# Graph network kernel: index rows moved as 96 rows and the last two rows in 16 pieces

## What was changed

The loads of src and dst, and the stores of the three code tables and of the permuted dst, went as one transfer of 97 or 98 rows (and, for the loads, one of the last, shorter row). They now go as one transfer of 96 rows. In the loads each of the two rows left follows as a transfer of its own, cut into 16 pieces; in the stores the two rows go together, as 2 x 8 pieces, and so does the padding behind each code table. The counts that the engines wait for are raised to match; one assertion is added.

```diff
--- before.py
+++ after.py
@@ -57,7 +57,7 @@
     EPAD = NC * CH
     TP_ = NC // CPP
     assert NS % UN == 0 and UN % S1 == 0 and UN % (4 * RQ) == 0 and 0 < TAIL <= P and (E - (NS - 1) * SC) % CPP == 0 and NC % CPP == 0
-    assert NS * SC == EPAD and 2 * TP_ == NS and (NCH - H2) % U2 == 0 and NBL > SB and E - FULL * CH > 0 and (E - FULL * CH) % CPP == 0 and 2 * W <= D and NS % 4 == 0
+    assert NS * SC == EPAD and 2 * TP_ == NS and (NCH - H2) % U2 == 0 and NBL > SB and E - FULL * CH > 0 and (E - FULL * CH) % CPP == 0 and 2 * W <= D and TP_ % 16 == 2 and NS % 4 == 0
     UG = -(-NB // 4)
     LAST = N - (NB - 1) * P
 
@@ -249,11 +249,18 @@
         def _(sp):
 
             LR = E - (TP_ - 1) * RE
+            TM = TP_ // 16 * 16
+
+            def load_words(t, flat, done):
+                sp.dma_start(t[0:TM, :], flat[0:TM * RE].rearrange("(a b) -> a b", b=RE)).then_inc(done, 16)
+                for r in range(TM, TP_):
+                    n = RE if r < TP_ - 1 else LR
+                    sp.dma_start(t[r:r + 1, 0:n].rearrange("a (k e) -> a k e", k=16),
+                                 flat[r * RE:r * RE + n].rearrange("(a k e) -> a k e", a=1, k=16)).then_inc(done, 16)
+
             sp.wait_ge(s_init, 1)
-            sp.dma_start(src_raw[0:TP_ - 1, :], src[0:(TP_ - 1) * RE].rearrange("(a b) -> a b", b=RE)).then_inc(s_sall, 16)
-            sp.dma_start(src_raw[TP_ - 1:TP_, 0:LR], src[(TP_ - 1) * RE:E].rearrange("(a b) -> a b", b=LR)).then_inc(s_sall, 16)
-            sp.dma_start(dst_raw[0:TP_ - 1, :], dst[0:(TP_ - 1) * RE].rearrange("(a b) -> a b", b=RE)).then_inc(s_dall, 16)
-            sp.dma_start(dst_raw[TP_ - 1:TP_, 0:LR], dst[(TP_ - 1) * RE:E].rearrange("(a b) -> a b", b=LR)).then_inc(s_dall, 16)
+            load_words(src_raw, src, s_sall)
+            load_words(dst_raw, dst, s_dall)
             sp.wait_ge(s_x, 16)
             sp.dma_start(x1v[:, 0:NB - 1, :], x[0:(NB - 1) * P, :].rearrange("(b p) d -> p b d", p=P)).then_inc(s_x, 16)
             sp.dma_start(x1v[0:LAST, NB - 1, :], x[(NB - 1) * P:N, :]).then_inc(s_x, 16)
@@ -265,8 +272,9 @@
 
             def put_codes(r, t, n):
                 sp.wait_ge(s_codes, n)
-                sp.dma_start(codes_dram[r, 0:EPAD].rearrange("(p e) -> p e", e=RE), t[:, :]).then_inc(s_coded, 16)
-                sp.dma_start(codes_dram[r, EPAD:EPAD + 4 * SC].rearrange("(p e) -> p e", e=RE), t[0:2, :]).then_inc(s_coded, 16)
+                sp.dma_start(codes_dram[r, 0:TM * RE].rearrange("(p e) -> p e", e=RE), t[0:TM, :]).then_inc(s_coded, 16)
+                for at, rows_ in ((TM * RE, t[TM:TP_, :]), (EPAD, t[0:2, :])):
+                    sp.dma_start(codes_dram[r, at:at + 2 * RE].rearrange("(p k e) -> p k e", p=2, k=8), rows_.rearrange("p (k e) -> p k e", k=8)).then_inc(s_coded, 16)
 
             put_codes(1, row_a, 1)
             put_codes(2, row_b, 2)
@@ -308,7 +316,7 @@
                         sp.wait_ge(b_done, pair0 + (2 * (g - RQ) + 2 + (0 if i is None else i * (UN // 2))))
                     load_rows(g + (0 if i is None else i * (UN // 4)), g % RQ)
 
-            sp.wait_ge(s_coded, 96)
+            sp.wait_ge(s_coded, 144)
             sp.wait_ge(s_free, 1)
             sp.wait_ge(s_max, 1)
             with sp.Fori(0, sp.value_load(visits[0:1, 7 * NC:7 * NC + 1], min_val=1, max_val=300)):
@@ -336,8 +344,9 @@
                 sp.dma_start(dst_b[b % SB], dst_turned[b * S2 * CH:(b + 1) * S2 * CH].rearrange("(a e) -> a e", a=1).broadcast_to([2 * GN, S2 * CH])).then_inc(ld2[b % SB], 16)
 
             sp.wait_ge(s_dstt, 1)
-            sp.dma_start(dst_turned.rearrange("(p e) -> p e", e=RE), dst_perm).then_inc(s_dsts, 16)
-            sp.wait_ge(s_dsts, 16)
+            sp.dma_start(dst_turned[0:TM * RE].rearrange("(p e) -> p e", e=RE), dst_perm[0:TM, :]).then_inc(s_dsts, 16)
+            sp.dma_start(dst_turned[TM * RE:EPAD].rearrange("(p k e) -> p k e", p=2, k=8), dst_perm[TM:TP_, :].rearrange("p (k e) -> p k e", k=8)).then_inc(s_dsts, 16)
+            sp.wait_ge(s_dsts, 32)
             sp.wait_ge(s_foldc, -(-NB // 3))
             for b in range(SB):
                 load_chunks(b)
@@ -391,7 +400,7 @@
             pool.wait_ge(s_const, 7)
             pool.memset(acc, 0.0).then_inc(s_acc0, 1)
             pool.memset(ones[:, :], 1.0)
-            pool.wait_ge(s_coded, 96)
+            pool.wait_ge(s_coded, 144)
             pool.wait_ge(s_rel, 1)
             pool.memset(present, 0.0).then_inc(s_pres0, 1)
 
@@ -492,7 +501,7 @@
             def lanes_first(t, h=2):
                 return t.rearrange("r (h j p) -> r h j p", h=2 * h, j=CPP)
 
-            dve.wait_ge(s_sall, 32)
+            dve.wait_ge(s_sall, 48)
             link(dve.tensor_scalar(lo_a, src_raw, 4, 7, ALU.logical_shift_right, ALU.bitwise_and))
             link(dve.tensor_scalar(lo_b, src_raw, 15, None, ALU.bitwise_and))
             link(dve.tensor_scalar(lanes_first(row_a), split(lo_a), -4.0, None, ALU.add))
@@ -506,7 +515,7 @@
             link(dve.tensor_tensor(row_q, row_q, sq_a, ALU.add))
             dve.sem_inc(s_codes, 1)
 
-            dve.wait_ge(s_dall, 32)
+            dve.wait_ge(s_dall, 48)
             link(dve.tensor_copy(dst_all, dst_raw))
             link(dve.tensor_scalar(dst_low, dst_all, 0.0, float(NPAD), ALU.is_lt, ALU.mult))
             link(dve.tensor_tensor(dst_low, dst_low, dst_all, ALU.add))
@@ -680,7 +689,7 @@
             accv = sums.rearrange("p (b e) -> p b e", e=EW)
             sum_q, sum_e, deg = accv[:, :, 0:D], accv[:, :, D:D2], accv[:, :, D2:EW]
             link(dve.tensor_scalar(sum_e, sum_e, 1e-6, None, ALU.add))
-            dve.wait_ge(s_dsts, 16)
+            dve.wait_ge(s_dsts, 32)
             link(dve.reciprocal(tmpv[:, :, :], sum_e))
             link(dve.tensor_tensor(tmpv[:, :, :], tmpv[:, :, :], sum_q, ALU.mult))
             link(dve.tensor_scalar(deg, deg, 0.5, None, ALU.is_gt))
```

## The computation

```python
_o = argsort(dst);  src, dst = src[_o], dst[_o]          # 200000 edges, sorted by dst
edge_attr: (200000, 2, 64) float32;  x: (6250, 64) float32

def L0(z, e, src, dst):                                   # z = x
    zmax = max(z, axis=-1);  e0, e1 = e[:, 0, :], e[:, 1, :]
    q = 0.95 * zmax[src] * e1 + e0
    sum_q, sum_ac = segment_sum(q, dst), segment_sum(e1, dst)
    z_new = 0.2 * z + 0.8 * sum_q / (sum_ac + 1e-06)
    return where(deg > 0, z_new, z)

def L1(x, Wq, Wk, Wv, Wout, src, dst):                    # 4 heads of 64
    Q, K, V = x @ Wq, x @ Wk, x @ Wv
    s = (Q[dst] * K[src]).sum(-1) / 8
    alpha = softmax of s over the edges of one dst
    out = mean over heads of segment_sum(alpha * V[src], dst)
    return x + out @ Wout

x = layernorm(x + L0(x, edge_attr, src, dst))
x = layernorm(x + L1(x, Wq, Wk, Wv, Wout, src, dst))
```

## Where the time went without the edit

| | |
|---|---|
| time, median of 3 (lowest to highest) | 2995.58 us (2989.38 to 2998.26) |
| profiled execution: its own time / span of the core | 2992.95 us / 2991.2 us |
| granted TensorE clock, mean of the span | 0.704 |
| busy, share of the span: PE, DVE, ACT, POOL | 73%, 59%, 44%, 62% |
| chain that ended last: POOL, PE, issue, DVE, DMA | 33%, 27%, 20%, 9%, 5% |

### One profiled run, no edit

How to read it: one execution, slowest core, us unless ns; L and a number is a source line. 1 busy time by engine, 2 the same in 40 slices (tenths; PEclk the granted TensorE clock), 3 DMA queues, 4 the chain that set the end, 5 groups by cost and what they waited for, 6 DMA issues and landing times.

```text
span 2991.2 us, 78102 instructions
## 1 busy us (share of the span) xinstructions
PE 2188.7 (73%) x25208; PEld 1580.3 (53%) x25209; DVE 1762.0 (59%) x5859; ACT 1316.8 (44%) x3754; POOL 1863.8 (62%) x2579
## 2 busy tenths in 40 slices
PE   0476676667738686787788877878779877879875
PEld 0455565556713454555565554655546555556655
DVE  2676766666262565555555565555555565656568
ACT  0443433343116444544444454444445454545443
POOL 1355555554114767777777777777777777777750
PEclk9988887787556867667656677566675666766577
DMA  1455555553110222212222121222221222212111
GB/s 43 148 182 166 182 164 165 166 170 116 22 27 16 42 40 42 43 36 42 43 43 42 36 47 38 43 43 43 43 43 35 43 42 42 43 35 47 38 21 23
DMA packets 175515, 197.69 MB, mean 66 GB/s; under 512 B 94963, under 2 KB 97699, under 8 KB 173025
## 3 DMA queue, kind: packets, MB, share of 16 engines
q1 hardware_dynamic: 124838, 138.90, 16.3%
q0 software_dynamic: 50048, 51.35, 9.3%
HBM read 184.87 MB, written 5.25 MB: 64 GB/s over the span
## 4 chain that ended last, share of the span: by engine, by line
POOL 33%; PE 27%; issue 20%; DVE 9%; DMA 5%; SPq 2%; ACT 2%; DVEq 1%; ACTq 0%; POOLq 0%
POOL XS L456 32%; DMA XS<-x_dram,dst_bs 5%; PE psN L1135 3%; PE psS L1281 3%; PE psM L1240 3%; PE psV L1240 3%; PE psM L1135 2%; PE psX L1126 2%; PE psV L1126 2%; PE psT L1235 1%; POOL XS L405 1%; DVE O L728 1%; DVE zm L623 1%; PE psN L1230 1%; PE psX L1230 1%
## 5 line engine op out<-in xcount | busy, mean ns | idle before, releaser
L456 POOL DMA_INDIRECT XS<-x_dram,dst_bs x1564 | 1494.9, 956 | 585.6 <-issue 444.9
L725 DVE SCALAR_TENSOR_TENSOR l_st<-l_st,alpha,rsum 64x1 f32 x782 | 170.3, 218 | 534.3 <-PE psV L1240 281.3
L1281 PE MATMUL psS<-XT,Ubuf 96*128 96x512 f32 x522 | 418.0, 896 | 19.8 <-ACT Ubuf L987 19.3
L797 DVE TENSOR_REDUCE rmax<-psS 128x1 f32<-128x512 f32 x391 | 270.4, 692 | 114.1 <-PE psS L1281 81.5
L1240 PEld LDWEIGHTS psV<-XS,PT 128*128 128x128 f32 x1568 | 287.3, 273 | 1.5 <-ACT PT L1036 1.2
L1240 PE MATMUL psV<-XS,PT 128*128 128x64 f32 x1568 | 286.9, 348 | 0.7 <-ACT PT L1036 0.7
L1240 PEld LDWEIGHTS psM<-XS,dst_bs 128*128 128x128 f32 x1560 | 284.6, 272 | 1.6 <-ACT dst_bs L1036 1.6
L1240 PE MATMUL psM<-XS,dst_bs 128*128 128x64 f32 x1560 | 283.7, 346 | 0.7 <-ACT dst_bs L1036 0.7
L1036 ACT COPY dst_bs<-psT 128x512 f32<-128x512 f32 x195 | 114.3, 586 | 345.8 <-PE psT L1235 344.2
L1036 ACT COPY PT<-psT 128x512 f32<-128x512 f32 x196 | 114.9, 586 | 340.1 <-PE psT L1235 339.5
L1230 PEld LDWEIGHTS psX<-ident,XS 128*128 128x128 f32 x392 | 59.1, 185 | 385.8 <-issue 385.2
(11 more groups left out here) (267 smaller groups left out, 4386.2 us busy)
## 6 DMA issues: line engine op xcount, KB each, us to landing
big<-in_edge_attr_2x SPq DMA_DIRECT2D x195, 512.0 KB, 4.0
big<-dst_turned SPq DMA_DIRECT2D x49, 512.0 KB
XS<-x_dram,dst_bs POOLq DMA_INDIRECT x1564, 2.4
O<-codes_dram SPq DMA_DIRECT2D x200, 6.0 KB
x_dram<-x SPq DMA_DIRECT2D x1, 1568.0 KB, 8.8
out<-big SPq DMA_DIRECT2D x12, 128.0 KB
codes_dram<-O SPq DMA_DIRECT2D x3, 392.0 KB
dst_turned<-big SPq DMA_DIRECT2D x1, 784.0 KB
```

What stands on the lines that cost most here:

```text
L456: pool.indirect_dma_start(xs(k, j), None, x1_dram, bass.IndirectOffsetOnAxis(ap=idx2[b % SB][:, k * CPP + j:k * CPP + j + 1], axis=0)).the ...
L725: dve.scalar_tensor_tensor(out=ls, in0=ls, scalar=al[half], in1=rs[half], op0=ALU.mult, op1=ALU.add)
L797: dve.tensor_reduce(rmax[:, q:q + 1], psSc[q][:, :], AX_X, ALU.max)
L1281: pe.matmul(psSc[1 - a][:, :], Ubuf[1 - a][:, :], XT[(J - 1) % 3][:, :], start=True, stop=True).then_inc(s_done, 1)
```

## On the chip

Faster: a run takes 1.5% less time than it did.

| | before | changed |
|---|---|---|
| time, median | 2995.08 us (4 runs, 2989.38 to 2998.26) | 2947.37 us (4 runs, 2945.87 to 2955.15) |
| profiled execution: its own time / span | 2992.95 / 2991.2 us | 2947.40 / 2945.7 us |
| granted TensorE clock, mean of the span | 0.704 | 0.689 |
| busy: PE, DVE, ACT, POOL | 73%, 59%, 44%, 62% | 75%, 60%, 45%, 63% |

The ratio is 0.9848 with a 95% interval of 0.9825 to 0.9871: 1.5% faster, 47.7 us by the medians.

The account below looks back on a forecast made before the run. Two transfers, src and dst through one DMA engine, were taken to bound the kernel where the change acts. 2995.6 - 47 (earlier edge loop) + 2 (issues) - 1 (lost wait) gave about 2950 us, range 2936 to 2965.

Parts of the forecast that it names:

- the edge stage start at 62 us: First loads of the edge loop: both chains into it shift together, so it starts at about 62 us instead of 106.95.
- took off 47 us: Whole kernel: the sum subtracted 47 us from 2995.6 for the earlier start of the edge loop.
- took off 1 for a wait: VectorE, before the edge loop: it loses a wait, worth 1 us in the sum.
- VectorE starts on dst 45 us earlier: First stage: src there near 13 us, 12 us of VectorE work on it, dst started at 25 instead of 70.16.
- The weights arrive 44 us earlier, and both chains shift together: First stage: weights land near 35 us instead of 78.8, and both chains into the edge loop move together.
- Eight added issues cost up to 2 us: SyncE: eight added issues cost about 0.5 us each, at most 2 us on the path.
- The stores bring nothing: Stores of the codes and of the turned dst: not waited for long, so given no gain.
- The strongest way to the other side: TensorE's clock: less idle time ahead costs 3% of it, up to 49 us back, time 2999 us; no chance of its own.

## Looking back

### Why the prediction was right, and where its steps missed

**The main cause, as predicted.** The kernel loaded src and dst (97 rows of 8 KB each) through one of sixteen DMA engines, at a DMA share of 0.06 and 27 GB/s, and the whole first stage hung on the two: VectorE waited 30.12 us for src and another 20.57 us for dst, and the first TensorE work waited for the weights, queued behind, until 78.8 us. Loaded as 96 rows, they keep all the engines busy (217 to 280 GB/s); VectorE waits 3.43 us for src and not at all for dst, and the first loads of the edge stage go out at 58.96 us and not at 106.95. With the loads alone changed and the stores put back the kernel was 51.2 us faster (ratio 0.9833, 0.9802 to 0.9864), with the stores alone the ratio was 0.9987 (0.9973 to 1.0001). With 94 rows instead of 97 in the large transfer, three rows in a small one and nothing else changed, two engines' worth was busy (share 0.13, 54 GB/s) and the edge stage started at 76.8 us. So it is the row count that sets how many engines a load gets, and the cutting of the last rows into 16 pieces does nothing that can be seen: with these left whole the kernel was 51.5 us faster than before. The Trainium skill, page DMA: Bandwidth & Descriptors, section Why a DMA increments its semaphore by 16 and not by 1, states a rule that fits all three counts: as many engines as the largest number up to 16 that divides the slowest dimension of both sides, which is 1 for 97, 2 for 94 and 16 for 96.

**The total was right, in part by luck: 2950 predicted, 2947.37 measured.** The prediction had the edge stage start at 62 us, 45 us earlier; it started at 58.96, 48.0 us earlier. Its sum took off 47 us, which none of its own steps gives (they give 45 for VectorE and 44 for the weights), added 2 for issues and took off 1 for a wait. These terms were less good than their sum:

- *VectorE starts on dst 45 us earlier.* It was 42.7. The 26.7 us on src (37.72 to 11.03 us) and the 20.57 us of waiting for dst make 47.3, but VectorE's block on src grew from 11.9 to 16.4 us, which the prediction had left at 12. Its first operation took 5.61 us and not 1.23, because it now falls on GpSimd's clearing of the sums, which used to be over long before. With the clearing moved to the front of GpSimd's program that operation took 1.33 us and the edge stage started 3.23 us earlier.
- *The weights arrive 44 us earlier, and both chains shift together.* They don't. dst and x moved at 217 GB/s together, where the prediction took 131 GB/s from a lone 512 KB transfer whose 4.0 us run from its issue to its landing; so the weights could be issued from 19.06 us on, and TensorE's first work came at 25.0 us and not at 35: 53.8 us earlier. The two chains had been near a tie before, with that of the weights the later one: VectorE waited 5.26 us for columns that TensorE and ScalarE had turned late. That wait vanished, and the prediction gave it 1 us. Loading the weights ahead of dst in the kernel before removed the wait too and shortened the way from VectorE's start on dst to the edge stage from 36.79 to 31.55 us. 42.73 + 5.26 = 47.99 us is the whole shift of the edge stage. In the sum the 47 us were 4.3 us too large and the 1 us for the wait 4.3 us too small; that the two cancelled is luck.
- *Eight added issues cost up to 2 us.* There are six (two for the loads, three for the codes, one for the permuted dst), and no sign of a cost on the path: only two come before x, and SyncE had spent 8.43 and 28.01 us on the issues of the two last rows before, where all six issues of src and dst now end at 7.6 us.
- *The stores bring nothing.* Right. While the stores of the codes ran, 98 rows moved at 257 GB/s already, and 96 rows at 261.

**The strongest way to the other side did not come.** It was that less idle time ahead would cost TensorE's clock in the attention stage, up to 49 us. The clock there did come out lower, 0.65 against 0.67, which is the 3% that this rival supposed; whether the earlier start did it isn't shown. But from the first gather to the end the kernel took 2111.5 us before and 2109.9 after: TensorE was busy 19 us longer in 2050 us and the stage took no longer, so in this pair a 3% lower clock did not cost the time, 49 us, that the rival put on it. In the edge stage a pair on one chip, one with the stores alone and one with the loads alone changed, had a clock of 0.94 in the first 31 us whether the stage started at 107 or at 59 us, and took 621.1 and 615.1 us. What stays open is the clock's scatter from one execution to the next: the edge stage from first loads to its end took 613.7 to 632.1 us in the eight traces, the late starts (621.1 to 628.3) inside the range of the early ones. In the pair of the result it was 4.1 us longer with the change (623.1 and 627.2), for which the runs show no cause. This sets the limit of what the times can show.

### What to carry to other kernels

Look at the DMA share while a large transfer is being waited for: a steady 0.06 is one engine's worth of sixteen, and then the count of rows is the thing to change, not the bytes. Here 97 rows moved at 27 GB/s, 94 at 54 and 96 at 217 and more, while a store of 98 rows (257 GB/s) did nearly as well as one of 96 (261). Before adding up a shift, follow every chain that joins after it: where two were nearly tied, the shift is that of the chain which is the later one after the change, plus the wait that the other one used to cause it. And ask what the earlier work will now run beside.

### What the runs showed of the hardware

VectorE was not slowed in proportion by GpSimd's clearing but stopped by it: the operation started at 11.03 us, the clearing ended at 15.53, and the operation was over at 16.64, 1.1 us after that, where alone it takes 1.23. The Trainium skill describes this on the page SBUF — State Buffer, section SBUF: two separate sides, as an exclusive lock on a pair of ports that VectorE and GpSimd share; the trace agrees, and the run with the clearing first, in which the operation took 1.33 us under the same DMA traffic, rules out the transfers as the cause. Not every operation of VectorE was held up: its own clearings beside the same one of GpSimd, between 5.31 and 7.59 us, took 0.06 to 0.48 us each. VectorE was stopped like this once more in each kernel, when GpSimd cleared the counts (5.4 us): one VectorE operation of 0.17 us took 5.29 us before and 5.23 us after.

The time that SyncE spends on an issue can be a wait in disguise. These are the issues of the last row of dst in the kernel before, and of its last two rows in the changed one:

```profile
15.04 28.01 SPq L256 DMA_DIRECT2D O<-in_dst  x1
```

```profile
6.99 0.57 SPq L258 DMA_DIRECT2D O<-in_dst  x2
```

The issue of one row of 5.2 KB took 28.01 us behind the 97-row loads, and x could be issued only at 43.35 us, though most engines stood idle (the DMA share was 0.06); with the loads spread, such an issue took 0.3 us. It is not gone altogether: the issue of the last 106 rows of x took 28.20 us before and still takes 10.23 us in the changed kernel, and the weights go out only behind it, at 73.14 and 19.06 us.
